# A 3x3 L1-distance layer on one core: the corner tap of each group is added by an on-chip transfer instead of a VectorE max-and-add, and the chunk is written out

## The chip, the cores and the metric

One core of one Trainium2 chip. The metric is the device time of one execution in microseconds (us), here the median of three runs. The profile is of one further execution.

## The reference, cut to what matters

The program is a convolution block (two rounds of a shift convolution, an "adder" convolution and a batch norm) and, after it, a token block (linear attention and a mixture of experts). The change touches the adder convolution alone, and that is where nearly all of the time goes:

```python
def adder_conv(x, w):        # x [32, 128, 28, 28], w [128, 128, 3, 3]
    p = patches(x, 3x3, pad 1)                       # [N, 128*9, 784]
    for each output channel c:
        out[c] = -sum_k |p[:, k, :] - w[c, k]|       # k over 128 input channels x 9 taps
```

It is called twice (layer 1 and layer 2) on 32 images.

## The kernel before

**The work.** Each layer handles the 32 images in 8 chunks of 4 images. A chunk is a tensor y of 128 partitions (input channels) by 112 rows by 28 columns. For every output channel and every one of the 9 taps, the shifted window of y (a "tile", 128 partitions by 2916, 3024 or 3136 elements; corner taps are the smallest, the middle tap the largest) goes through one elementwise operation with the weight, and TensorE sums it over partitions and taps. The 128 output channels are 4 groups of 32, and the loop runs over 32 channels per group: one "channel" below means one output channel in each of the 4 groups.

**Who makes the tiles.** |y-w| is made by ScalarE (`activation Abs`, line 488), or written as 2 max(y,w) - y - w, where VectorE makes max(y,w) (`tensor_scalar max`, line 405) and the rest comes from plane sums that open the accumulation. In the table `CHANNEL`, "a" is a ScalarE tile, "v" a VectorE tile and "m" a merged one: VectorE makes the max of a side tap, then adds the max of a corner tap on top of it in place with `scalar_tensor_tensor` (line 415), so that TensorE reads two taps in one pass. So a channel has 8 "quads" (4 tiles, one per group) for 9 taps, with 4 merged tiles in it, one per quad at most: 15 ScalarE tiles and 17 VectorE tiles, 4 of these followed by a max-and-add.

**TensorE.** A quad (line 600) is 7 banks by 4 groups: 28 matmuls in the program and 56 in the trace, where each fp32 matmul stands as two. The weight is `pick`, 128x32 with one column of -1 or -2, and the four groups use four different 32-column strips. The last matmul of a quad raises `quads_done`.

**Rings.** ScalarE writes into a ring of 5 tile slots, VectorE into one of 6. Before a tile is made its engine waits for `quads_done` of the quad that read that slot's former tile (`freed_by`), and each engine makes its tiles strictly in the order of its plan (`ACT_PLAN`, `DVE_PLAN`). TensorE waits for both engines' tile counts before each quad.

**Loops and helpers.** A chunk runs as 8 steps of 4 channels, in a hardware loop. [...] The shift convolution of the next chunk ("piece", line 559, 9 matmuls in the program) is put at the head of steps 1 to 7, and its result is copied to the other y (line 467). At a chunk's end ("turn") the 7 sums are copied out of PSUM (lines 422 and 496), SyncE stores them, and TensorE opens the next chunk's sums (line 611). DMAs are all issued by SyncE; GpSimd issues none.

Of the kernel before, what the change touches and what calls it, by code (L numbers as in the profile page):

```python
# [5 lines left out]
F32 = mybir.dt.float32  # L6
# [5 lines left out]
C = 128  # L12
# [14 lines left out]
JS = 4  # L27
STEPS = PER_GROUP // JS
ACT_SLOTS, DVE_SLOTS = 5, 6
# [6 lines left out]
MERGED = ((N, NW), (WEST, SW), (EAST, NE), (S, SE))  # L36
# [16 lines left out]
PIECE_AT, SUM_AT = 20, 45  # L53
SUM_QUAD = 16
SUM_ROW = 32

# [11 lines left out]
def plan():  # L68

    quads, act, dve = [], [], []  # L70
    first, last = [], []
    for p in range(JS):
        first.append(len(quads))
        for taps, makers in CHANNEL:
            q, quad = len(quads), []
            for g, (tap, maker) in enumerate(zip(taps, makers)):
                tiles = act if maker == "a" else dve
                corner = MERGED[g][1] if maker == "m" else None
                assert maker != "m" or tap == MERGED[g][0]
                quad.append((len(tiles), maker, p, tap))  # L80
                tiles.append((q, p, g, tap, corner))
            quads.append(quad)
        last.append(len(quads) - 1)
        for g in range(GROUPS):
            seen = [quad[g][3] for quad in quads[first[p]:]] + [MERGED[g][1]]
            assert sorted(seen) == list(range(TAPS))
    return quads, act, dve, first, last


QUAD_PLAN, ACT_PLAN, DVE_PLAN, FIRST_QUAD, LAST_QUAD = plan()  # L90
QUADS = len(QUAD_PLAN)
ACT_TILES, DVE_TILES = len(ACT_PLAN), len(DVE_PLAN)
DVE_BASES = sum(corner is not None for _, _, _, _, corner in DVE_PLAN)


def first_of(tiles, p):

    return min(n for n, tile in enumerate(tiles) if tile[1] == p)
# [28 lines left out]

def adder_layer(nc, name, chunks, load_chunk, norm, w_shift, w_add, store, stats_out):
# [4 lines left out]
    with ctx:  # L133
# [7 lines left out]
        dve_ring = sb("dve_ring", [C, DVE_SLOTS, PIX])  # L141
        y = [sb(f"y{i}", [C, ROWS, W]) for i in range(2)]
# [3 lines left out]
        w_now = sb("w_now", [C, JS, GROUPS, TAPS])  # L146
        strip = sb("strip", [C, 2, 2 * PER_GROUP - 1])
        pick = sb("pick", [C, JS, 2, PER_GROUP])
# [40 lines left out]
        staged = sem("staged")  # L189
        act_tiles = sem("act_tiles")  # L190
        dve_tiles = sem("dve_tiles")
        dve_base = sem("dve_base")
        quads_done = sem("quads_done")
        act_kept = sem("act_kept")
# [9 lines left out]
        N_CLEARED = 16  # L204
# [15 lines left out]
        def within(tile, base, tap):  # L220

            (b0, _), (d0, _) = rows_within(base), cols_within(base)
            (r0, r1), (c0, c1) = rows_within(tap), cols_within(tap)
            return tile[:, r0 - b0:r1 - b0, c0 - d0:c1 - d0]
# [13 lines left out]
        def piece_in(tap, row0):  # L238
            c0, c1 = cols_within(tap)
            left = tap % 3 - 1  # L240
            if isinstance(row0, int):
                return xin[:, row0 + tap // 3 * IMGS:row0 + tap // 3 * IMGS + BANK_ROWS, c0 + left:c1 + left]
            return xin[:, bass.ds(row0 + tap // 3 * IMGS, BANK_ROWS), c0 + left:c1 + left]
# [32 lines left out]
        def over_steps(eng, first, last, step):  # L276
            with eng.Fori(first, last) as jj:
                step(jj)
# [44 lines left out]
        def _(pool):  # L323
# [16 lines left out]
            pool.memset(w_now[:], 0.0).then_inc(cleared, 1)  # L340
            pool.wait_ge(cleared, N_CLEARED)
            pool.wait_ge(weights_in, 32)

            def stage(c, jj):
                for p in range(JS):

                    pool.wait_ge(quads_done, (c * STEPS + jj) * QUADS + LAST_QUAD[p] + 1)
                    pool.sem_inc(passed, 1)
                    j = jj * JS + p
                    pool.tensor_copy(w_now[:, p, :, :], wadd[:, :, bass.ds(j, 1), :].rearrange("p g o t -> p g (o t)"))\  # L350
                        .then_inc(staged, 1)
                    for s in range(2):
                        pool.tensor_copy(pick[:, p, s, :], strip[:, s, bass.ds(PER_GROUP - 1 - j, PER_GROUP)])\  # L353
                            .then_inc(staged, 1)

            def chunk_help(c, parity, more):
                stage(c, 0)
                over_steps(pool, 1, STEPS, lambda jj: stage(c, jj))

            over_chunks(pool, chunk_help)  # L360

        @block.vector
        def _(dve):
# [26 lines left out]
            def body(c, parity, jj, results_out=None):  # L390
                u = c * STEPS + jj
                bases = 0
                for q in range(QUADS):
                    merged = None
                    mine = [t for t in range(DVE_TILES) if DVE_PLAN[t][0] == q]
                    for t in sorted(mine, key=lambda t: DVE_PLAN[t][4] is None):
                        _, p, g, tap, corner = DVE_PLAN[t]
                        if t == DVE_AHEAD and results_out:
                            results_out()
                        if t == first_of(DVE_PLAN, p):  # L400
                            dve.wait_ge(staged, u * (3 * JS) + 3 * (p + 1))
                        tile = tile_of(dve_ring, DVE_SLOT[t], tap)
                        w = w_now[:, p, g, tap:tap + 1]
                        dve.wait_ge(quads_done, u * QUADS + QUADS + freed_by(DVE_BEFORE[t], DVE_PLAN))
                        made = dve.tensor_scalar(tile, window(y[parity], tap), w, None, ALU.max)  # L405
                        if corner is None:
                            made.then_inc(dve_tiles, 1)
                        else:
                            made.then_inc(dve_base, 1)
                            bases += 1  # L410
                            merged = within(tile, tap, corner), p, g, corner
                    if merged:
                        part, p, g, corner = merged
                        dve.wait_ge(dve_base, u * DVE_BASES + bases)
                        dve.scalar_tensor_tensor(part, window(y[parity], corner), w_now[:, p, g, corner:corner + 1], part,  # L415
                                                 ALU.max, ALU.add).then_inc(dve_tiles, 1)

            def results(c):
                dve.wait_ge(quads_done, (c + 1) * STEPS * QUADS + QUADS)
# [17 lines left out]
            def first():  # L437
                y_whole(0)
                body(0, 0, 0)
# [1050 lines left out]
```

## Time and profile before

| | |
|---|---|
| median of three runs | 24596.36 us (24592.78 to 24604.76) |
| the profiled execution's own time | 24622.52 us |
| its span, first to last instruction | 24620.8 us |
| mean granted TensorE clock | 0.984 of full speed |
| TensorE, VectorE, ScalarE busy | 94%, 91%, 87% of the span |

The span starts with the weights of layer 1; layer 1's quads begin at 109 us, layer 2's end at 23037.5 us, and the token block takes the rest. The sum below is made against the span of 24620.8 us; the profiled execution is 26 us above the median.

How to read it: busy times of engines overlap, so shares don't add up. A row with "<-" at its end tells what the idle time of the engine ended with. A matmul's duration is longer than its place in the pipe, so TensorE's pace is read from the start of one round of matmuls to the start of the next.

### The profile page before, as it was taken

What the parts mean: (1) busy time and instruction counts of PE and PEld (TensorE: products, weight loads), DVE (VectorE), ACT (ScalarE), POOL (GpSimd) and SP (SyncE); (2) the same over time, 40 slices, a digit from 0 to 9 for tenths busy, and PEclk for the clock granted to TensorE, in tenths of its full rate; (3) what the DMA queues carried; (4) which work ended last, traced back from release to release, by engine and by line L of the source; (5) the groups of instructions that cost most, each with busy time, mean ns of one, the idle gap of its engine ahead of it and who ended that gap; (6) DMA issues with size and microseconds to landing.
All of it is one profiled execution on the core that took longest, in us unless ns stands there. A gap on an engine that the chain in (4) does not pass through costs nothing. (4 is left out here: it accounts for less than half of the span.)

```text
span 24620.8 us, 534882 instructions
## 1 busy us (share of the span) xinstructions
PE 23263.6 (94%) x239444; PEld 9571.9 (39%) x239444; DVE 22405.4 (91%) x14754; ACT 21480.3 (87%) x9419; POOL 8696.0 (35%) x1719
## 2 busy tenths in 40 slices
PE   9999999999999999998999999999999999999888
PEld 3333333333333333333333333333333333333466
DVE  8999999999999999998999999999999999999766
ACT  7989999898999989997999999999999999999533
POOL 3333333433333343353333334333333334355100
PEclk9999999999999999999999999999999999999999
DMA  0000000000000000000000000000000000000100
GB/s 9 2 7 2 4 4 2 7 2 7 2 4 4 2 7 1 4 2 11 2 2 7 2 7 2 4 4 2 7 2 7 2 4 4 2 4 2 18 25 24
DMA packets 264951, 130.05 MB, mean 5 GB/s; under 512 B 246504, under 2 KB 247792, under 8 KB 260720
## 3 DMA queue, kind: packets, MB, share of 16 engines
q1 hardware_dynamic: 262768, 95.01, 2.7%
q8 instruction: 2094, 34.31, 0.6%
q14 instruction: 89, 0.73, 0.0%
HBM read 54.56 MB, written 38.54 MB: 4 GB/s over the span
## 5 line engine op out<-in xcount | busy, mean ns | idle before, releaser
L488 ACT ACTIVATE l_act_ring<-l_y,l_w_now 128x3024 f32<-128x3024 f32 (+2 forms) x7680 | 20772.7, 2792 | 1792.2 <-PE l_psum L600 1787.8
L600 PE MATMUL l_psum<-l_dve_ring,l_pick 128*32 128x448 f32 (+2 forms) x121856 | 20809.2, 523 | 467.4 <-DVE l_dve_ring L415 463.6
L600 PE MATMUL l_psum<-l_act_ring,l_pick 128*32 128x448 f32 (+2 forms) x107520 | 20792.8, 525 | 242.5 <-DVE l_dve_ring L415 242.5
L405 DVE TENSOR_SCALAR l_dve_ring<-l_y,l_w_now 128x3024 f32<-128x3024 f32 (+2 forms) x8704 | 14953.9, 1772 | 1595.5 <-PE l_psum L600 1495.9
L350 POOL COPY l_w_now<-l_wadd 128x36 f32 (+1 forms) x512 | 7045.7, 13761 | 14116.0 <-PE l_psum L600 14115.2
L600 PEld LDWEIGHTS l_psum<-l_act_ring,l_pick 128*32 128x32 f32 x107520 | 6840.0, 110 | 7307.3 <-issue 6081.9
L600 PEld LDWEIGHTS l_psum<-l_dve_ring,l_pick 128*32 128x32 f32 x121856 | 6940.8, 110 | 6095.3 <-issue 4870.0
L415 DVE SCALAR_TENSOR_TENSOR l_dve_ring<-l_y,l_w_now,l_dve_ring 128x2916 f32<-128x2916 f32 x2048 | 6653.5, 3249 | 0.0
L353 POOL COPY l_pick<-l_strip 128x32 f32 (+1 forms) x1024 | 1543.8, 1535 | 0.0
L559 PE MATMUL l_psum<-l_xin,l_wq 128*128 (+2 forms) x2016 | 824.4, 567 | 283.1 <-issue 156.6
L559 PEld LDWEIGHTS l_psum<-l_xin,l_wq 128*128 128x128 f32 x2016 | 399.5, 202 | 714.5 <-issue 714.3
L1182 ACT ACTIVATE t_scaled<-t_psum,t_gate 112x128 f32<-112x128 f32 x896 | 256.3, 370 | 397.8 <-PE t_psum L1309 397.8
L1080 DVE SCALAR_TENSOR_TENSOR t_t<-t_psum,t_gate,t_t 112x128 f32<-112x128 f32 x896 | 313.5, 350 | 305.6 <-PE t_psum L1309 281.7
L1309 PE MATMUL t_psum<-t_w_expert,t_norm_b_ch 128*112 128x512 f32 x896 | 445.1, 620 | 91.8 <-ACT t_scaled L1182 61.2
L913 POOL TENSOR_SCALAR t_var_b<-t_mv_b 112x7 f32<-112x7 f32 x32 | 8.0, 249 | 1315.9 <-DVE t_mv_b L951 1315.9
L1320 PE MATMUL t_psum<-t_ident,t_scaled 112*128 112x112 f32 x1792 | 267.9, 294 | 0.0
L611 PE MATMUL l_psum<-l_planes,l_planes_w 18*128 18x448 f32 x224 | 166.2, 915 | 87.1 <-DVE l_xin L422 58.1
L1320 PEld LDWEIGHTS t_psum<-t_ident,t_scaled 112*128 112x128 f32 x1792 | 227.1, 199 | 25.5 <-issue 3.2
L1309 PEld LDWEIGHTS t_psum<-t_w_expert,t_norm_b_ch 128*112 128x112 f32 x896 | 142.8, 179 | 223.5 <-issue 148.7
L1141 ACT COPY t_t_tok<-t_psum 112x896 f32<-112x896 f32 x32 | 29.0, 906 | 176.9 <-PE t_psum L1238 176.9
L1146 ACT COPY t_out_ch<-t_psum 128x448 f32<-128x448 f32 x64 | 28.0, 489 | 130.3 <-PE t_psum L1322 130.3
L521 ACT ACTIVATE l_y<-l_psum 128x448 f32<-128x448 f32 x14 | 7.6, 544 | 146.6 <-PE l_psum L559 146.6
(146 smaller groups left out, 3141.6 us busy)
## 6 DMA issues: line engine op xcount, KB each, us to landing
l_xin<-x SPq DMA_DIRECT2D x32, 392.0 KB, 7.5
kept<-l_xin SPq DMA_DIRECT2D x8, 1568.0 KB, 5.1
l_xin<-kept SPq DMA_DIRECT2D x8, 1568.0 KB, 6.6
kept<-l_xin SPq DMA_DIRECT2D x32, 392.0 KB, 19.0
t_conv_in<-kept SPq DMA_DIRECT2D x32, 392.0 KB, 3.4
t_x_in<-x SPq DMA_DIRECT2D x32, 392.0 KB, 3.9
out<-t_out_ch SPq DMA_DIRECT2D x32, 392.0 KB, 2.4
l_act_ring<-w_shift SPq DMA_DIRECT2D x2, 576.0 KB, 3.7
```

The lines of the kernel that those rows point to most:

```text
L350: pool.tensor_copy(w_now[:, p, :, :], wadd[:, :, bass.ds(j, 1), :].rearrange("p g o t -> p g (o t)"))\
L353: pool.tensor_copy(pick[:, p, s, :], strip[:, s, bass.ds(PER_GROUP - 1 - j, PER_GROUP)])\
L405: made = dve.tensor_scalar(tile, window(y[parity], tap), w, None, ALU.max)
L415: dve.scalar_tensor_tensor(part, window(y[parity], corner), w_now[:, p, g, corner:corner + 1], part, ALU.max, ALU.add).then_inc(dve_tiles, 1)
L488: act.activation(tile_of(act_ring, ACT_SLOT[t], tap), window(y[parity], tap), ACT.Abs, bias=w_now[:, p, g, tap:tap + 1], scale=-1.0).then_ ...
L559: last = pe.matmul(piece_out(ps, tap), wq[:, tap, :], piece_in(tap, row0), start=(tap == MID), stop=(tap == SE), skip_group_check=True)
L600: last = pe.matmul(bank_out(g, tap, b), pick[:, p, 0 if maker == "a" else 1, :], bank_in(tile, tap, b), start=False, stop=False, skip_grou ...
L611: pe.matmul(dist[:, b, :], planes_w[:, :], planes[0:2 * TAPS, b * BANK_PIX:(b + 1) * BANK_PIX], start=True, stop=False, skip_group_check=True)
L1080: dve.scalar_tensor_tensor(t3[:, t, :], psum[0:TT, EXPERTS + 1, (e - ACT_E) * C:(e - ACT_E + 1) * C], gate[:, t, e:e + 1], src[:, t, :], A ...
L1182: last = act.activation(scaled[:, t, e, :], psum[0:TT, EXPERTS, e * C:(e + 1) * C], ACT.Identity, bias=0.0, scale=gate[:, t, e:e + 1])
L1309: pe.matmul(psum[0:TT, EXPERTS + half, :], norm_b_ch[:, cols(t)], w_expert[:, half * PER_BANK * C:(half + 1) * PER_BANK * C], start=True, ...
L1320: pe.matmul(ch_tile(B67, t), scaled[:, t, e, :], ident[0:TT, 0:TT], start=False, stop=False)
```

## The change

The chunk is written out: no loop over steps, so a channel's weights and `pick` columns are read straight from `wadd` and `strip`, and GpSimd stages nothing. The merged tiles are now two per quad, in the WEST quad (groups 0 and 1, with the corner NW) and in the EAST quad (groups 2 and 3, with NE). VectorE makes the corner's max into one of two `corners` buffers, then the side tile's max into its ring slot; GpSimd waits for both and issues a DMA from SBUF to SBUF that adds the corner onto the tile (`accum_op=ALU.add`); TensorE waits for that DMA before the quad. Merged tiles stand in VectorE's order one and a half quads ahead of their use (`EARLY`). VectorE's ring has 5 slots in place of 6. A channel has 14 ScalarE tiles, 18 VectorE tiles and 4 corners. The next chunk's piece is spread, one tap per two or three quads. At a chunk's end each bank is copied when its own last matmul is done (`bank_done`). Both layers share one statistics buffer.

```diff
-ACT_SLOTS, DVE_SLOTS = 5, 6
+ACT_SLOTS, DVE_SLOTS, CORNER_SLOTS = 5, 5, 2
-MERGED = ((N, NW), (WEST, SW), (EAST, NE), (S, SE))
+MERGED = ((WEST, NW), (WEST, NW), (EAST, NE), (EAST, NE))
 CHANNEL = (
-    ((N, N, N, N), "mvaa"),
-    ((MID, MID, MID, MID), "avav"),
-    ((WEST, WEST, WEST, WEST), "amva"),
-    ((SW, SE, SW, SW), "vaav"),
-    ((EAST, EAST, EAST, EAST), "vama"),
-    ((SE, NE, SE, NE), "vava"),
-    ((S, S, S, S), "aavm"),
-    ((NE, NW, NW, NW), "avvv"),
+    ((N, N, N, N), "vaav"),
+    ((MID, MID, MID, MID), "avva"),
+    ((WEST, WEST, WEST, WEST), "mmaa"),
+    ((NE, NE, NW, NW), "vava"),
+    ((SW, SW, SW, SW), "avav"),
+    ((EAST, EAST, EAST, EAST), "aamm"),
+    ((S, S, S, S), "vavv"),
+    ((SE, SE, SE, SE), "avvv"),
 )
+EARLY = 1
+FIRST_PIECE, PIECE_EVERY = 20, 32
+TAP_AT = tuple(5 * n // 2 for n in range(TAPS))
+    dve.sort(key=lambda tile: tile[0] if tile[4] is None else tile[0] - EARLY - 0.5)
...
-            def stage(c, jj):
...
+            def merges(c, parity, more):
+                for n, t in enumerate(MERGES):
+                    _, j, g, tap, corner = DVE_PLAN[t]
+                    pool.wait_ge(corner_made, c * len(MERGES) + n + 1)
                     pool.sem_inc(passed, 1)
+                    pool.wait_ge(dve_tiles, c * DVE_TILES + t + 1)
+                    pool.sem_inc(passed, 1)
+                    pool.dma_start(corner_part(dve_ring, DVE_SLOT[t], tap, corner),
+                                   corners[:, n % CORNER_SLOTS, :].rearrange("p (k x) -> p k x", k=2), accum_op=ALU.add,
+                                   max_dma_last_dim=HALF_CORNER * 4).then_inc(merged[n % CORNER_SLOTS], 16)
...
+            def corner_tile(c, parity, n):
+                _, j, g, _, corner = DVE_PLAN[MERGES[n]]
+                slot, before = n % CORNER_SLOTS, n // CORNER_SLOTS
+                dve.wait_ge(merged[slot], 16 * (c * PER_SLOT + before))
+                dve.tensor_scalar(corners[:, slot, :].rearrange("p (r w) -> p r w", w=W - 1), window(y[parity], corner),
+                                  w_of(g, j, corner), None, ALU.max).then_inc(corner_made, 1)
+
+            def tiles(c, parity, first, last, results_out=None):
+                for t in range(first, last):
+                    _, j, g, tap, corner = DVE_PLAN[t]
...
+                    if corner is not None:
+                        corner_tile(c, parity, MERGES.index(t))
+                    dve.wait_ge(quads_done, c * QUADS + QUADS + freed_by(DVE_BEFORE[t], DVE_PLAN))
+                    dve.tensor_scalar(tile_of(dve_ring, DVE_SLOT[t], tap), window(y[parity], tap), w_of(g, j, tap), None,
+                                      ALU.max).then_inc(dve_tiles, 1)
...
-            def quads(c, parity, more, jj):
...
+            def quads(c, parity, more, first, last):
+                for q in range(first, last):
+                    if more:
+                        for n in range(TAPS):
+                            if piece_of(q, TAP_AT[n]) is not None:
+                                next_piece(c, piece_of(q, TAP_AT[n]), n)
...
+                    pe.wait_ge(dve_tiles, c * DVE_TILES + made_by(q))
+                    for g, (t, maker, j, tap) in enumerate(QUAD_PLAN[q]):
+                        if maker == "m":
+                            n = MERGES.index(t)
+                            pe.wait_ge(merged[n % CORNER_SLOTS], 16 * (c * PER_SLOT + n // CORNER_SLOTS + 1))
...
+                        if q == QUADS - 1 and b < BANKS - 1:
+                            done.then_inc(bank_done, 1)
+                    done.then_inc(quads_done, 1)
```

The 18 VectorE tiles of a channel in their new order, numbered 0 to 17, each with the quad that reads it (q0 to q7 are the lines of `CHANNEL`) and the quad whose end frees its slot, as `plan`, `slot_plan` and `freed_by` give them (′ is the channel before; with 5 slots it is the quad that read the tile five places earlier):

```
tile   0   1   2c  3c  4   5   6   7   8c  9c  10  11  12  13  14  15  16  17
read   q0  q0  q2  q2  q1  q1  q3  q3  q5  q5  q4  q4  q6  q6  q6  q7  q7  q7
freed  q6' q6' q7' q7' q7' q0  q0  q2  q2  q1  q1  q3  q3  q5  q5  q4  q4  q6
```

Here c marks a merged tile, before which VectorE makes its corner. The table is for a channel in mid-chunk; the place in the ring shifts from channel to channel, the distances don't.

## Rows read from the trace of the kernel before

**Rows 1.** The page: span, and busy time of each engine.

```profile
span 24620.8 us, 534882 instructions
PE 23263.6 (94%) x239444; PEld 9571.9 (39%) x239444; DVE 22405.4 (91%) x14754; ACT 21480.3 (87%) x9419; POOL 8696.0 (35%) x1719
```

**Rows 2.** Layer 1's last chunk: busy PE, PEld, DVE, ACT, POOL; then clock, DMA.

```profile
10500.00:11400.00 900.00, 856.05 (x9460) 333.92 (x9456) 875.29 (x445) 852.68 (x317) 517.56 (x63) 1.00 0.01 2
```

**Rows 3.** Groups of instructions by form, same stretch: busy us, mean ns, idle before.

```profile
L488 ACT ACTIVATE l_act_ring<-l_y,l_w_now 128x3024 f32<-128x3024 f32 x170 | 471.9, 2809 | 40.1 <-PE l_psum L600 40.1
...
L405 DVE TENSOR_SCALAR l_dve_ring<-l_y,l_w_now 128x3024 f32<-128x3024 f32 x169 | 295.7, 1788 | 24.7 <-PE l_psum L600 24.7
...
L415 DVE SCALAR_TENSOR_TENSOR l_dve_ring<-l_y,l_w_now,l_dve_ring 128x2916 f32<-128x2916 f32 x84 | 272.9, 3248 | 0.0
L405 DVE TENSOR_SCALAR l_dve_ring<-l_y,l_w_now 128x2916 f32<-128x2916 f32 x150 | 252.5, 1731 | 0.0
...
L405 DVE TENSOR_SCALAR l_dve_ring<-l_y,l_w_now 128x3136 f32<-128x3136 f32 x42 | 75.8, 1846 | 0.0
```

**Rows 4.** Who waited for whom, same stretch: us in total, times, longest.

```profile
PE l_psum L600 <- DVE l_dve_ring L415: 42.0, 30, 1.9
DVE l_dve_ring L405 <- PE l_psum L600: 24.7, 21, 2.1
PE l_psum L600 <- POOL l_w_now L350: 1.9, 1, 1.9
```

**Rows 5.** TensorE in order of time across a quad's end: start, us.

```profile
10502.78 0.55 PE L600 MATMUL l_psum<-l_act_ring,l_pick 128*32 128x448 f32 x2
...
10503.16 0.55 PE L600 MATMUL l_psum<-l_act_ring,l_pick 128*32 128x448 f32 x2
...
10504.19 0.45 PE L600 MATMUL l_psum<-l_act_ring,l_pick 128*32 128x336 f32 x2
...
10504.47 0.44 PE L600 MATMUL l_psum<-l_act_ring,l_pick 128*32 128x324 f32 x1
...
10505.02 0.53 PE L600 MATMUL l_psum<-l_act_ring,l_pick 128*32 128x432 f32 x1
...
10505.38 0.53 PE L600 MATMUL l_psum<-l_act_ring,l_pick 128*32 128x432 f32 x1
...
10511.44 0.48 PE L600 MATMUL l_psum<-l_dve_ring,l_pick 128*32 128x336 f32 x2 [1.89 <-DVE l_dve_ring L415]
```

**Rows 6.** VectorE in order of time over the same quads.

```profile
10504.72 3.50 DVE L405 TENSOR_SCALAR l_dve_ring<-l_y,l_w_now 128x3024 f32<-128x3024 f32 x2 [0.46 <-PE l_psum L600]
10508.14 3.25 DVE L415 SCALAR_TENSOR_TENSOR l_dve_ring<-l_y,l_w_now,l_dve_ring 128x2916 f32<-128x2916 f32 x1
```

**Rows 7.** DMA of one store, 7282 to 7290 us, and its landing.

```profile
q1 hardware_dynamic: 144, 1.61, 47.3%
...
kept<-l_xin SPq DMA_DIRECT2D x1, 1568.0 KB, 5.1
```

**Rows 8.** GpSimd copies and VectorE in order of time near 5620 us.

```profile
5620.46 0.36 POOL L353 COPY l_pick<-l_strip 128x32 f32 x2
5620.76 1.72 POOL L350 COPY l_w_now<-l_wadd 128x36 f32 x1
...
5620.62 1.79 DVE L405 TENSOR_SCALAR l_dve_ring<-l_y,l_w_now 128x3024 f32<-128x3024 f32 x1 [0.17 <-PE l_psum L600]
```

**Rows 9.** Stretches during and after TensorE waits, columns as in rows 2.

```profile
1894.20:1896.50 2.30, 0.00 (x0) 0.00 (x1) 2.30 (x2) 2.30 (x2) 2.04 (x2) 0.97 0.00 0
1896.50:1899.80 3.30, 3.29 (x5) 1.71 (x6) 3.30 (x3) 1.26 (x1) 3.10 (x2) 0.50 0.02 5
...
1716.40:1722.40 6.00, 6.00 (x9) 2.88 (x10) 2.62 (x1) 0.00 (x0) 0.00 (x0) 0.51 0.00 0
```

**Rows 10.** The page: the pieces, and the fetching of instructions.

```profile
L559 PE MATMUL l_psum<-l_xin,l_wq 128*128 (+2 forms) x2016 | 824.4, 567 | 283.1 <-issue 156.6
...
q8 instruction: 2094, 34.31, 0.6%
```

More of the change, by code:

```diff
@@ L70, in plan @@
     quads, act, dve = [], [], []
-    first, last = [], []
-    for p in range(JS):
-        first.append(len(quads))
+    for j in range(PER_GROUP):
         for taps, makers in CHANNEL:
@@ L218, in tile_of, with corner_part @@
             return ring[:, slot, 0:(r1 - r0) * (c1 - c0)].rearrange("p (r w) -> p r w", w=c1 - c0)
[L220 to L224, printed above, removed]
+        def corner_part(ring, slot, base, tap):
+            (b0, _), (r0, r1) = rows_within(base), rows_within(tap)
+            return ring[:, slot, (r0 - b0) * (W - 1):(r1 - b0) * (W - 1)].rearrange("p (k x) -> p k x", k=2)
         def bank_rows(tap, b):
@@ L274, in through_chunks, with pick, w_of @@
             finish(chunks - 1)
-        def over_steps(eng, first, last, step):
-            with eng.Fori(first, last) as jj:
-                step(jj)
+        def pick(j, by_max):
+            return strip[:, by_max, PER_GROUP - 1 - j:2 * PER_GROUP - 1 - j]
+        def w_of(g, j, tap):
+            return wadd[:, g, j, tap:tap + 1]
         block = ctx.enter_context(nc.Block())
@@ L388, in _ @@
             dve.wait_ge(edge_in, 16 * EDGE_DMAS)
[L390 to L416, printed above, removed]
@@ new lines, in tiles @@
+            def tiles(c, parity, more, first, last, results_out=None):
+                for q in range(first, last):
+                    if more:
+                        if q == NORM_AT:
+                            normalise(c + 1)
+                        if piece_of(q, KEEP_AT) is not None:
+                            keep_piece(c, parity, piece_of(q, KEEP_AT))
+                        if piece_of(q, KEEP_SUM_AT) is not None:
+                            keep_sum(c, piece_of(q, KEEP_SUM_AT))
+                    for t in range(ACT_TILES):
+                        if ACT_PLAN[t][0] != q:
+                            continue
+                        _, j, g, tap, _ = ACT_PLAN[t]
+                        if t == ACT_AHEAD and results_out:
+                            results_out()
+                        act.wait_ge(quads_done, c * QUADS + QUADS + freed_by(ACT_BEFORE[t], ACT_PLAN))
+                        act.activation(tile_of(act_ring, ACT_SLOT[t], tap), window(y[parity], tap), ACT.Abs,
+                                       bias=w_of(g, j, tap), scale=-1.0).then_inc(act_tiles, 1)
@@ L587, in quads, with next_piece @@
-            def quads(c, parity, more, jj):
-                u = c * STEPS + jj
-                for q, quad in enumerate(QUAD_PLAN):
-                    for p in range(JS):
-                        if q == FIRST_QUAD[p]:
-                            pe.wait_ge(staged, u * (3 * JS) + 3 * (p + 1))
-                    if q == SUM_QUAD and more:
-                        next_sum(c, parity, jj)
-                    pe.wait_ge(act_tiles, u * ACT_TILES + sum(t[0] <= q for t in ACT_PLAN))
-                    pe.wait_ge(dve_tiles, u * DVE_TILES + sum(t[0] <= q for t in DVE_PLAN))
+            def next_piece(c, k, n):
+                tap = (MID,) + tuple(t for t in range(TAPS) if t != MID)
+                if n == 0:
+                    input_ready(c + 1)
+                    pe.wait_ge(sum_kept, BANKS * (c + 1) + k)
+                last = pe.matmul(piece_out(piece_ps, tap[n]), wq[:, tap[n], :], piece_in(tap[n], k * BANK_ROWS), start=(n == 0),
+                                 stop=(n == TAPS - 1), skip_group_check=True)
+                if n == TAPS - 1:
+                    last.then_inc(piece_done, 1)
@@ L597, in quads @@
                     for b in range(BANKS):
[L598 removed]
+                        for g, (t, maker, j, tap) in enumerate(QUAD_PLAN[q]):
                             tile = tile_of(act_ring, ACT_SLOT[t], tap) if maker == "a" else tile_of(dve_ring, DVE_SLOT[t], tap)
[L600 to L601 removed]
```

159 lines of the change are left out of this document (66 added, 93 removed).

## The prediction, made before any run of the changed kernel

> **What bounds the kernel now.** I read the page first. TensorE, VectorE and ScalarE are all near 90% [rows 1], so no share of the whole run names the bound. The stretch view of a chunk without pieces does: there VectorE works 875 of 900 us, and TensorE 856 [rows 2]. The stretch holds 9460 matmuls; 448 make a channel, so a channel takes 900 x 448 / 9460 = 42.6 us. The waits agree: TensorE waits 42.0 us for the max-and-add, VectorE gets 24.7 us of waits back from TensorE [rows 4]. So VectorE binds by a little, and the other two are close behind.
>
> A channel's floor on TensorE comes from rounds of four matmuls: 0.375 us for 448 columns, 0.36 for 432, 0.28 for the shortened banks [rows 5]. A quad is 14 rounds: 5.25 us for the middle tap, 5.04 for WEST and EAST, 5.06 for N and S (12 x 0.375 + 2 x 0.28), 4.88 for a corner tap (12 x 0.36 + 2 x 0.28). Eight quads sum to 40.1 us.
>
> **What the change removes.** Four max-and-adds of 3.25 us per channel go; four corners and one more tile of 1.73 to 1.79 us come [rows 3]. Two tiles of 3024 elements end after 3.50 us, where 2 x 1.79 would be 3.58: they overlap by 0.08, so one follows another after 1.71 us, and by the same overlap after 1.65 (2916) and 1.76 (3136) [rows 3, 6]. VectorE then has 9 x 1.71 + 2 x 1.76 + 11 x 1.65 = 37.1 us of work per channel. ScalarE loses one tile of about 2.8 us of 15 [rows 3]. By work alone TensorE's 40.1 us would bind.
>
> **What it adds: order.** The work is not free to spread. The table of the change says which quad must end before a VectorE tile may be made, and several tiles are freed by the very quad ahead of their reader. Each such place is a round trip. Two handoffs have a price in the trace: VectorE starts at 10504.72, 0.25 us after TensorE could go on at 10504.47 [rows 5, 6]; TensorE starts at 10511.44, 0.05 us after the max-and-add that started at 10508.14 and took 3.25, which with the 0.08 us is 0.13 us [rows 5, 6]. I walk through one channel in three parts, each from the moment its zero names.
>
> Part A, zero at the end of the last q7. Tiles 2 and 3 wait for that q7. VectorE makes tile 2 by 0.25 + 1.71 = 1.96, the next corner by 3.61, tile 3 by 5.32, tiles 4 and 5 (MID) by 7.08 and 8.84; 5 also needs q0, which ends at 5.06. So q1 starts at 8.97, a wait of 3.9 us, and ends at 14.2.
>
> Part B, zero at the end of q2. Tile 7 waits for q2: q3 starts at 0.25 + 1.65 + 0.13 = 2.03 and ends at 6.91. VectorE goes on with corner 3.55, tile 8 at 5.26, corner 6.91, tile 9 at 8.62, tiles 10 and 11 by 11.92. So q4 starts at 12.05, a wait of 5.1 us, and ends at 16.9.
>
> Part C, zero at the end of q5. Tiles 13 and 14 both wait for q5: q6 starts at 0.25 + 3.42 + 0.13 = 3.8 and ends at 8.86. Tile 17 waits for q6: q7 starts at 10.89 and ends at 15.8.
>
> If the transfers cost nothing more, q2 follows q1 (A is 14.2 + 5.04 = 19.3), q5 follows q4 (B is 16.9 + 5.04 = 22.0), and a channel takes 19.3 + 22.0 + 15.8 = 57.0 us. **The ring alone makes it slower than 42.6.**
>
> **What it adds: the transfers.** The kernel before has no DMA that accumulates and none from GpSimd. The nearest is a plain store: 47.3% of 8 us is 3.78 us of work on all 16 engines, and it lands after 5.1, so 1.3 us lie outside; I take 1.4 [rows 7]. A corner is 128 x 2916 x 4 = 1.49 MB against 1.61, so one pass is 3.5 us. An accumulation reads two streams for each one it writes. The bounds are one pass (3.5 us, the second read beside the first) and three passes one after another (10.5 us); I take two, 7.0 us, as the row counts what one stream in and one out take together. GpSimd's issue is bounded by its copies: 0.2 us in a gap of VectorE (two in 0.36), 1.7 us beside a VectorE tile [rows 8]; I take the middle, 1.0.
>
> In A the first DMA may go at 2.04 (tile 2's end). Both are done at 2.04 + 1.0 + 2 x 7.0 + 1.4 = 18.4; the second tile is ready before the first DMA ends, so it only queues. q1 ended at 14.2, so q2 waits 4.3 us, starts at 18.5, ends at 23.5. In B the first goes at 5.34, both are done at 21.7, q5 waits 4.9 us and ends at 26.8. The channel is 23.5 + 26.8 + 15.8 = 66.1 us. While TensorE waits, q2's or q5's 56 matmuls and all behind stand; VectorE soon stands too, its slots unfreed. GpSimd's queue holds only later merges. VectorE's own wait for a corner buffer (the DMA two places back) costs nothing: the quad that needed that DMA is past.
>
> **What it adds: the clock.** TensorE idled 2.3 us and then ran 3.3 us at 0.50, the lower level (1.2 of 2.4 GHz); after a longer wait it still worked 6.0 us at 0.51 [rows 9]. So a wait costs some 1.65 to 3.0 us of lost pace. Per channel five waits are 3.8 us or longer. The slow stretches after the waits at q1 and q4 are covered by the transfers still running; those after q2, q5 and q6 are not. I add 3 x 1.65 = 5.0 us; the bounds are 0 and 3 x 3.0 = 9. Channel: 71.1 us.
>
> **The small edits.** GpSimd's staging copies go: TensorE waited for one once in 900 us, 1.9 us [rows 4], so this is nothing. Pieces are spread over quads: 824.4 us of matmuls, 14 of 16 of them beside quads, 721 us [rows 10]; now they fall into waits, so they come off the rest. The bank-wise end of a chunk and the shared statistics touch 16 chunk ends and are put at nothing beside 512 channels; either way they would shift the sum by less than the clock term. SP's queue keeps its DMAs. Written out or looped, 34.31 MB over 534882 instructions is 64 bytes for each one executed [rows 1, 10], so fetching doesn't grow; should a fetch come late behind the accumulations, it falls into the same waits. I put it at nothing.
>
> **The sum.** There are 512 channels (2 layers, 8 chunks, 32). Before, 512 x 42.6 = 21,820 us, so 2,800 of the span of 24,620.8 are the rest (weights, pieces, turns, tokens). After: 2,800 - 721 = 2,080, and 512 x 71.1 = 36,400: 38,480 against that span. The profiled execution took 24,622.5, 26 us over the median, so I say 38,450 us.
>
> **The port.** A GpSimd copy beside VectorE's tiles takes one VectorE tile's time, 1.72 against 0.18 us [rows 8]: it gets in when the tile ends. The Trainium skill (SBUF — State Buffer, section "SBUF: two separate sides") has a rule against this change: VectorE, in a mode that uses both its ports, holds the port that GpSimd needs, so the descriptors of a GpSimd DMA aren't written meanwhile, and a DMA of about 620 ns alone took about 3100. The trace agrees on the lock for copies; no run here shows it for a DMA. By that page's figure an issue would cost 2.5 us more, an estimate, the channel 5 us and the run some 2,560 us more.
>
> **The rivals.**
> - *Transfers hidden.* If one pass is right, both DMAs of A are done by 5.40 + 1.0 + 3.5 + 1.4 = 11.3, before q1 ends, those of B by 14.6. Then 57.0 us, 512 x 57.0 + 2,080 = 31,260; with 5.0 us of clock 33,800. For it: the DMA engines are 1% busy [rows 2]. Against: an accumulation has to read twice. 15%.
> - *GpSimd locked out.* An issue needs several accesses, each waiting for a VectorE tile's end. With four, 4 x 1.72 = 6.9 us in place of 1.0, twice per channel: 77.9 us without the clock, 41,960; with it 44,500. For it: the copies. Against: VectorE stands often in this order, which opens the port. 14%.
> - *Three passes.* 7 us more per pair, 80.1 us, 43,090, with the clock 45,650. 12%.
> - *Faster.* The order doesn't bind, because the slots come free earlier than the table says. Then TensorE's 40.1 us decide: 512 x 40.1 + 2,800 = 23,330. The point from which it decides is 2.5 us of waits per channel; the table gives 57.0 - 40.1 = 16.9 without any transfer. For it: every engine's work shrinks. 5%.
> - *No change.* A balance of these within 0.2%, which is about 49 us and what a measurement can tell: 2%.
>
> **How the numbers follow.** The forecast, two passes, keeps 52%; its own range is 64.5 us (issue 0.2) without clock, 35,100, to 76.7 (issue 1.8, clock 9), 41,350. The range for 8 in 10 takes in the hidden transfers, the lock and three passes with the clock: 31,000 to 46,000 us. It leaves out the last two rivals, 7%, and what lies beyond its own ends. Faster 0.05, same 0.02, slower 0.93.
>
> **What would show it.** Right: VectorE busy below 65% in a chunk, its waits for TensorE's quads more than ten times as long in a chunk as now; TensorE waiting at q1, q3, q4, q6 and q7 for VectorE's line, at q2 and q5 for the DMA; granted clock well under 1; landing of the accumulations 9 us alone and about 16 for the second of a pair. Wrong: a channel under 57 us breaks the walk through the ring; no wait at q2 and q5 breaks the transfer's price; long GpSimd issues with landings short after them would be the lock.

## The result, and the profile after

The changed kernel takes **42,550.18 us** (median of four runs, 42,539.76 to 42,553.77) against 24,600.56 us for the kernel before (four runs beside them). The ratio is 1.7296, with a 95% interval of 1.7266 to 1.7326. The direction and the range of the prediction held; the number, 38,450, was 4,100 us too low and lies below the result by more than the forecast's own range allowed (its upper end was 41,350).

The page of the changed kernel, the span and the busy times of the engines (compare [rows 1]):

```profile
span 42552.0 us, 533794 instructions
PE 29074.2 (68%) x239456; PEld 9898.8 (23%) x239456; DVE 20569.6 (48%) x15266; ACT 20457.5 (48%) x8907; POOL 3264.9 (8%) x2229
```

VectorE's work fell by 1,840 us and its share fell from 91% to 48%: no engine limits the kernel by its work any more. TensorE has as many matmuls as before, yet is busy 5,800 us longer. It is the same work at a lower pace; the mean granted clock is 0.845, where it was 0.984.

A stretch of 900 us in layer 1's last chunk, where no pieces run, as in [rows 2], then one channel and its parts, from the end of one q7 to the end of the next (busy PE, PEld, DVE, ACT, POOL; then granted clock, DMA share, GB/s):

```profile
19200.00:20100.00 900.00, 591.62 (x5172) 209.70 (x5164) 442.02 (x256) 441.33 (x161) 67.92 (x46) 0.85 0.43 76
...
20004.25:20082.61 78.36, 51.70 (x453) 18.26 (x449) 37.99 (x22) 38.53 (x14) 5.62 (x4) 0.85 0.44 77
20009.50:20013.64 4.14, 0.01 (x2) 0.03 (x1) 4.14 (x4) 4.07 (x2) 1.49 (x1) 1.00 1.03 180
20013.64:20020.85 7.21, 7.16 (x56) 2.62 (x56) 1.50 (x1) 1.37 (x1) 0.00 (x0) 0.76 1.03 181
20020.85:20025.88 5.03, 0.01 (x1) 0.04 (x2) 0.00 (x0) 5.02 (x2) 0.00 (x0) 0.83 0.84 148
20025.88:20033.50 7.62, 7.62 (x56) 2.42 (x56) 0.00 (x0) 0.33 (x1) 0.00 (x0) 0.66 0.01 2
20033.50:20035.63 2.13, 0.18 (x4) 0.03 (x1) 1.88 (x2) 1.88 (x1) 0.00 (x0) 1.00 0.00 0
20035.63:20040.74 5.11, 5.10 (x56) 2.05 (x56) 5.11 (x4) 3.56 (x2) 1.32 (x1) 1.00 0.00 0
20040.74:20045.97 5.23, 0.00 (x1) 0.03 (x2) 5.23 (x4) 5.17 (x2) 1.44 (x2) 0.88 0.94 166
20045.97:20053.80 7.83, 7.82 (x56) 2.44 (x56) 1.55 (x1) 0.35 (x1) 0.00 (x0) 0.65 1.05 186
20053.80:20058.41 4.61, 0.00 (x0) 0.03 (x1) 0.00 (x0) 4.55 (x2) 0.00 (x0) 0.99 0.82 143
20058.41:20065.13 6.72, 6.72 (x56) 2.16 (x56) 0.00 (x0) 0.88 (x1) 0.00 (x0) 0.75 0.01 2
20065.13:20069.03 3.90, 0.19 (x4) 0.03 (x1) 3.65 (x3) 3.65 (x2) 0.00 (x0) 0.94 0.00 0
20069.03:20075.57 6.54, 6.54 (x56) 2.11 (x56) 3.15 (x2) 1.97 (x1) 0.00 (x0) 0.77 0.00 0
20077.70:20082.61 4.91, 4.91 (x57) 2.21 (x61) 4.91 (x3) 1.03 (x1) 0.00 (x0) 1.00 0.01 3
```

This table is the whole result. A row with 56 matmuls is a quad; a row of nearly none is TensorE standing. It stands ahead of q1, q2, q3, q4, q5, q6 and (20075.57 to 20077.70, no row) q7. In two of these seven waits, ahead of q2 and q5, VectorE is idle and the DMA engines are at work (0.84 and 0.82). Five quads, q1, q2, q4, q5 and q6, ran at a clock of 0.65 to 0.77, that is partly at the lower level of 1.2 GHz, for 6.5 to 7.8 us instead of the 5 us of q3.

Who waited for whom, in the 900 us (compare [rows 4]):

```profile
DVE l_dve_ring L414 <- PE l_psum L611: 467.7, 47, 19.0
...
PE l_psum L611 <- DVE l_dve_ring L414: 196.2, 58, 5.2
PE l_psum L611 <- DMA l_dve_ring<-l_corners: 89.5, 18, 5.8
```

VectorE's waits for quads are 19 times those of [rows 4], TensorE's for VectorE 4.7 times, and the DMA has entered as a third party.

VectorE over the same channel in order of time (compare [rows 6]):

```profile
20004.50 1.80 DVE L414 TENSOR_SCALAR l_dve_ring<-l_y,l_wadd 128x3024 f32<-128x3024 f32 x1 [0.25 <-PE l_psum L611]
20006.21 1.73 DVE L403 TENSOR_SCALAR l_corners<-l_y,l_wadd 128x2916 f32<-128x2916 f32 x1
20007.85 7.28 DVE L414 TENSOR_SCALAR l_dve_ring<-l_y,l_wadd 128x3024 f32<-128x3024 f32 x4
20033.75 1.74 DVE L414 TENSOR_SCALAR l_dve_ring<-l_y,l_wadd 128x2916 f32<-128x2916 f32 x1 [18.61 <-PE l_psum L611]
```

The run of VectorE stops at 20015.13, since every slot of the ring waits for a quad, and nothing is made for 18.61 us. The first line shows the ring's handoff: 0.25 us after q7's end, the very price taken from [rows 5, 6].

The first two of GpSimd's four issues in that channel, and the landing of all 2,048 of the run (compare [rows 7, 8]):

```profile
20006.88 1.38 POOL L365 DMA_DIRECT2D l_dve_ring<-l_corners  x1 [40.79 <-DVE l_dve_ring L414]
20010.39 1.49 POOL L365 DMA_DIRECT2D l_dve_ring<-l_corners  x1 [2.14 <-DVE l_dve_ring L414]
```

```profile
q0 software_dynamic: 557056, 3057.78, 40.8%
...
l_dve_ring<-l_corners POOLq DMA_DIRECT2D x2048, 1458.0 KB, 14.7
```

All 16 DMA engines worked 40.8% of 42,552 us for 2,048 transfers, about 8.5 us for each. In the packets' records the first pair of this channel runs from its first packet to the end of its last in 16.57 us, 8.3 us for each; the middle one of all pairs takes 16.59. A packet of 5,832 bytes takes 528 ns in the mean.

### The profile page after: what moved, and what is told of

It is laid out like the page before. It is cut to its first block and busy times, and to the rows that moved or that the text cites. A ratio compares the mean times of both kernels' runs of the same rounds, so it can differ in the third digit from the quotient of the medians.

```text
span 42552.0 us, 533794 instructions
## 1 busy us (share of the span) xinstructions
PE 29074.2 (68%) x239456; PEld 9898.8 (23%) x239456; DVE 20569.6 (48%) x15266; ACT 20457.5 (48%) x8907; POOL 3264.9 (8%) x2229
## 3 DMA queue, kind: packets, MB, share of 16 engines
q0 software_dynamic: 557056, 3057.78, 40.8%
## 5 line engine op out<-in xcount | busy, mean ns | idle before, releaser
L611 PE MATMUL l_psum<-l_act_ring,l_strip 128*32 128x448 f32 (+2 forms) x100352 | 26515.7, 630 | 7753.9 <-DVE l_dve_ring L414 5283.9
L611 PE MATMUL l_psum<-l_dve_ring,l_strip 128*32 128x448 f32 (+2 forms) x129024 | 26521.8, 620 | 5290.8 <-DMA l_dve_ring<-l_corners 2699.5
L490 ACT ACTIVATE l_act_ring<-l_y,l_wadd 128x3024 f32<-128x3024 f32 (+2 forms) x7168 | 19746.3, 2793 | 20773.4 <-PE l_psum L611 20755.1
L414 DVE TENSOR_SCALAR l_dve_ring<-l_y,l_wadd 128x3024 f32<-128x3024 f32 (+2 forms) x9216 | 16199.9, 1807 | 21380.6 <-PE l_psum L611 21282.5
L611 PEld LDWEIGHTS l_psum<-l_act_ring,l_strip 128*32 128x32 f32 x100352 | 7672.8, 128 | 17199.0 <-issue 12250.9
L611 PEld LDWEIGHTS l_psum<-l_dve_ring,l_strip 128*32 128x32 f32 x129024 | 7859.0, 127 | 13839.1 <-issue 10457.9
L365 POOL DMA_DIRECT2D l_dve_ring<-l_corners x2048 | 3122.8, 1526 | 37741.2 <-DVE l_dve_ring L414 37007.5
L403 DVE TENSOR_SCALAR l_corners<-l_y,l_wadd 128x2916 f32<-128x2916 f32 x2048 | 3550.5, 1734 | 0.0
L584 PE MATMUL l_psum<-l_xin,l_wq 128*128 128x432 f32 (+1 forms) x1764 | 883.3, 582 | 0.0
L1262 PE MATMUL t_psum<-t_norm_a_ch,t_w_qkv 128*128 128x448 f32 (+1 forms) x256 | 149.1, 752 | 1.0 <-ACT t_norm_a_ch L1154 1.0
```

Source lines behind the costliest of these rows:

```text
L365: pool.dma_start(corner_part(dve_ring, DVE_SLOT[t], tap, corner), corners[:, n % CORNER_SLOTS, :].rearrange("p (k x) -> p k x", k=2), accu ...
L403: dve.tensor_scalar(corners[:, slot, :].rearrange("p (r w) -> p r w", w=W - 1), window(y[parity], corner), w_of(g, j, corner), None, ALU.m ...
L414: dve.tensor_scalar(tile_of(dve_ring, DVE_SLOT[t], tap), window(y[parity], tap), w_of(g, j, tap), None, ALU.max).then_inc(dve_tiles, 1)
L490: act.activation(tile_of(act_ring, ACT_SLOT[t], tap), window(y[parity], tap), ACT.Abs, bias=w_of(g, j, tap), scale=-1.0).then_inc(act_tile ...
L584: last = pe.matmul(piece_out(piece_ps, tap[n]), wq[:, tap[n], :], piece_in(tap[n], k * BANK_ROWS), start=(n == 0), stop=(n == TAPS - 1), s ...
L611: done = pe.matmul(bank_out(g, tap, b), pick(j, 0 if maker == "a" else 1), bank_in(tile, tap, b), start=False, stop=False, skip_group_chec ...
```

## The experiments

The prediction laid the loss on two things: the order of the ring, and the transfers on the path. Each diff is against the changed kernel, except where the text names another. The first three kernels and the one with the plain copy stand beside a run of before of 24,612.53 us, the others beside 24,604 to 24,608. A time given with a ratio is the median of four runs; the others are single runs.

**No transfer at all.**

```diff
-            over_chunks(pool, merges)
...
-                dve.wait_ge(merged[slot], 16 * (c * PER_SLOT + before))
...
-                        if maker == "m":
-                            n = MERGES.index(t)
-                            pe.wait_ge(merged[n % CORNER_SLOTS], 16 * (c * PER_SLOT + n // CORNER_SLOTS + 1))
```

> The changed kernel with the accumulating transfers left out, and with them TensorE's and VectorE's waits for them; the corner is still made but is not added, so one tap of each group is missing from the sum. Order and ring stay. My theory (three costs per channel: ring waits 17 us, transfers about 9 to 12 us, clock about 6 us): the waits at q1, q3, q4, q6, q7 stay as they are, q2 and q5 start at once, a channel takes 57 us and with lower clock after three long waits about 62, so some 33,800 us (31,300 to 35,000). Rival (the transfers are the whole loss, the ring order costs nothing by itself): 42 to 43 us per channel, about 24,000 us.

Measured: 33,751.2 us, clock 0.914. So half of the loss is there without any DMA, and it has the size that the walk through the ring plus the clock gave (33,800). That the two agree within 50 us is in part luck: from the first matmul of a chunk's first quad to the last of its last, a channel takes 61.4 us in most of the 14 chunks with pieces and 65.1 in the two without, where 62 was charged. The waits are those of the walk in the chunks without pieces (3.8, 2.0, 4.9, 3.7 and 2.0 us); there the slow quads cost 8 us in place of 5. A stretch with pieces, then one without:

```profile
9000.00:9900.00 900.00, 692.32 (x6720) 226.55 (x6712) 556.89 (x328) 575.43 (x218) 0.00 (x0) 0.94 0.01 1
...
15000.00:15900.00 900.00, 673.09 (x6236) 241.05 (x6228) 520.02 (x307) 533.35 (x195) 0.00 (x0) 0.84 0.00 1
```

The waits of its whole execution:

```profile
DVE l_dve_ring L412 <- PE l_psum L605: 12796.6, 2064, 20.2
ACT l_act_ring L488 <- PE l_psum L605: 12087.1, 3152, 20.5
PE l_psum L605 <- DVE l_dve_ring L412: 7468.0, 2574, 5.4
```

In the changed kernel the third line, TensorE waiting for VectorE's line, is 7,760.6 us in 2,574 waits: the transfers left it almost as it was and added theirs.

**Transfers, but the merged tiles made in their turn.**

```diff
-EARLY = 1
+EARLY = 0
```

> EARLY = 0: merged tiles are made just before their own quad, the transfers stay. My theory: the ring waits nearly vanish (2 us left), but each pair of transfers is then fully in TensorE's way, about 15 us twice per channel; the sum is about the same, 78 us per channel, 41,000 to 43,500 us, with the waits moved from VectorE's line to the DMA. Rival (the early place costs nothing and only wins lead): the pair loses 10 us of lead twice, some 98 us per channel and 52,000 us.

Measured: 42,424.17 us, clock 0.805.

```profile
DVE l_dve_ring L414 <- PE l_psum L611: 21168.4, 2364, 25.5
...
PE l_psum L611 <- DMA l_dve_ring<-l_corners: 15266.7, 1024, 22.5
...
PE l_psum L611 <- DVE l_dve_ring L414: 1052.4, 542, 3.6
```

TensorE's waits have changed places. For VectorE it waits 1,052 us instead of 7,760; for the DMA 15,267 us instead of 5,162, 14.9 us ahead of each of the 1,024 quads that read merged tiles.

**In turn, and no transfer**: both edits.

> EARLY = 0 and no transfers, the corner again not added. My theory: 44.5 us per channel, 24,400 to 25,200 us, so the early place of the merged tiles alone costs some 9,000 us against the run without transfers in the early order. Rival (the ring order costs nothing, or 5 slots are too few in any order): the same time as the run without transfers.

Measured: 24,941.52 us, clock 0.987. The four kernels make a table:

| | merged tiles a quad and a half ahead | in their turn |
|---|---|---|
| with transfers | 42,550 | 42,424 |
| without | 33,751 | 24,942 |

The order alone costs 8,810 us (lower row), the transfers alone 17,483 us (right column). Together they cost no more than the transfers alone. Making the tiles early takes 10,100 us off TensorE's wait for the DMA, and pays for it with 6,700 us of waits for VectorE and, by the page, with 3,330 us more of matmul time (29,074.2 us busy against 25,744.5) for the same matmuls: the waits are more in number, and the quads after them run at the lower clock. In 19,200 to 20,100 us the granted clock is 0.81 while TensorE works with the early order, and 0.90 in turn; the mean of the whole run is lower in turn (0.805 against 0.845) only because it takes in the waits of some 15 us, in which the clock falls to 0.65 in the mean. So the early order is no help in a ring of five.

**A plain copy in place of the accumulation.**

```diff
-                                   corners[:, n % CORNER_SLOTS, :].rearrange("p (k x) -> p k x", k=2), accum_op=ALU.add,
+                                   corners[:, n % CORNER_SLOTS, :].rearrange("p (k x) -> p k x", k=2),
```

> The same transfers as plain copies, from the same queue with the same bytes and descriptors; the corner replaces part of the tile in place of being added. My theory (a transfer is dear because an accumulation reads twice): a 5832-byte packet takes about 0.22 us in place of 0.53, both transfers of a pair are done before q2 and q5 could start, and the time is within 1,000 us of the run without transfers, about 33,800 us. Rival (GpSimd's issue or the port it shares with VectorE is the price): landing stays over 12 us and the time near 41,000 to 42,500 us. Second rival (ring order costs nothing): under 26,000 us.

Measured: 34,561.28 us, 810 us over the kernel without transfers.

```profile
q0 software_dynamic: 557056, 3057.78, 30.3%
...
l_dve_ring<-l_corners POOLq DMA_DIRECT2D x2048, 1458.0 KB, 9.1
```

30.3% of 34,559.5 us is 5.1 us of all 16 engines for each copy (10.7 us for the middle one of the pairs in the packets' records), with 319 ns a packet in the mean: about half of the packets take some 0.24 us, the others some 0.40. I had expected 0.22 us.

**The same copy, to HBM.** The diff is against the kernel with the plain copy.

```diff
-                    pool.dma_start(corner_part(dve_ring, DVE_SLOT[t], tap, corner),
+                    pool.dma_start(aside[n % CORNER_SLOTS].rearrange("p (k x) -> p k x", k=2),
```

> The kernel with plain copies in place of accumulations, but with each copy's destination moved from VectorE's ring to a scratch buffer in HBM: the same 1.49 MB, the same queue of GpSimd's, the same packets of 5,832 bytes. The corners are left out of the result. The prediction priced one pass at 3.5 us by a store of outputs to HBM; a plain copy from SBUF to SBUF on this queue was measured at 5.3 us. Theory (it is the destination in SBUF that makes the pass dearer than the store): 3.5 to 3.9 us a copy, a pair in 7.0 to 7.8 us, packets of about 0.22 us; TensorE waits some 3 us less at q2 and at q5, but e2's copies already wait little there, so the time is 33,700 to 34,600 us. Rival (it is GpSimd's queue, whose packets are made while it runs): a pair in 10.6 us as before, packets at 0.26 us, 34,560 us within 200.

Measured: 33,923.27 us.

```profile
q0 software_dynamic: 557056, 3057.78, 22.2%
...
l_aside<-l_corners POOLq DMA_DIRECT2D x2048, 1458.0 KB, 6.6
```

22.2% of 33,921.5 us is 3.7 us for each copy, 229 ns a packet, on GpSimd's queue, where the store of [rows 7] gives 3.5 for as many bytes. So the queue costs at most 0.2 us, the destination in SBUF costs 1.4 to 1.6 us a pass, and accumulating costs 3.0 to 3.4 us more.

**The accumulation in smaller packets.**

```diff
-                                   max_dma_last_dim=HALF_CORNER * 4).then_inc(merged[n % CORNER_SLOTS], 16)
+                                   max_dma_last_dim=HALF_CORNER * 2).then_inc(merged[n % CORNER_SLOTS], 16)
```

> The changed kernel, with each accumulating transfer written as 2,916-byte rows where it had 5,832-byte ones: as many bytes in twice as many packets. The whole of the computation is kept. Theory (an accumulation is paid by the byte): a packet takes about 0.26 us, a transfer 8.3 us as before, and the time is within 400 us of the changed kernel's 42,550. Rival (an accumulation is paid by the packet, a round trip for each): a packet stays near 0.5 us, a transfer takes up to 16.5 us, and with two in a row ahead of q2 and of q5 the channel is 15 to 33 us longer: 50,000 to 60,000 us.

Measured: 44,139.93 us, which neither theory gave.

```profile
q0 software_dynamic: 1081344, 3057.78, 40.7%
```

```profile
L365 POOL DMA_DIRECT2D l_dve_ring<-l_corners x2048 | 6533.7, 3195 | 35904.3 <-DVE l_dve_ring L414 35483.9 <-issue 420.4
```

The transfer is paid by the byte, as the theory had it: a packet takes 273 ns where one of twice the size took 528, and 40.7% of 44,138 us is 8.8 us for each against 8.5. What I left out is GpSimd's issue, 3,195 ns where it was 1,526. Two of them per channel lie ahead of a quad, so 512 x 2 x 1.67 = 1,710 us; 1,590 more were measured. So part of the fixed price is paid by the packet, on GpSimd.

**The chunk written out, without transfers.** VectorE keeps its max-and-add, its six slots and the old table of quads. Two things go along with it. The max-and-add now follows its side tile at once; in the kernel before it came after the quad's other VectorE tiles (two tiles, then the max-and-add, in [rows 6]). And the ring's plan now runs over the whole chunk: in the steps of four channels, 20 of 68 tiles took the slot of the tile five places earlier, as if the ring had five slots; written out, 10 of 544 do.

```diff
-ACT_SLOTS, DVE_SLOTS, CORNER_SLOTS = 5, 5, 2
+ACT_SLOTS, DVE_SLOTS = 5, 6
-MERGED = ((WEST, NW), (WEST, NW), (EAST, NE), (EAST, NE))
+MERGED = ((N, NW), (WEST, SW), (EAST, NE), (S, SE))
...
+                        dve.scalar_tensor_tensor(part, window(y[parity], corner), w_of(g, j, corner), part,
+                                                 ALU.max, ALU.add).then_inc(dve_tiles, 1)
```

> The written-out chunk alone: its order of quads and its halves, with VectorE's max-and-add of the kernel before, VectorE's ring of six slots as before, and no transfer and no corner buffer. The whole of the computation is kept. Theory (the loss is the transfers and the shorter ring that makes place for their corner buffers, and nothing in writing the chunk out costs): TensorE stays the bound at 40.1 us a channel, with about 1.7 to 2.5 us of the pauses that the kernel before had, so 41.8 to 42.6 us a channel, 23,500 to 24,000 us, granted clock 0.97 or more, TensorE's waits for VectorE's line under 300 us. Rival (the written-out order or its eight halves that belong to no quad whole cost time by themselves): over 25,000 us, with waits at the halves.

Measured: 23,858.46 us, ratio to before 0.9693 (0.9677 to 0.971), clock 0.987. **This version beats both kernels.** 600 us of its layer 1's last chunk:

```profile
10050.00:10650.00 600.00, 580.23 (x6436) 267.78 (x6430) 597.98 (x302) 580.77 (x216) 0.00 (x0) 1.00 0.01 1
```

A channel takes 600 x 448 / 6436 = 41.8 us, 0.8 less than before; VectorE hardly pauses. My expectation had the time right but not the bound in such a chunk, which is VectorE. In its whole execution TensorE waits 110.6 us for VectorE's line (before, 706.1 for the max-and-add). Over the whole of the two chunks without pieces a channel takes 41.9 us, 0.8 to 0.9 less than before; in the others 42.6 to 42.9, some 1.5 less, so the rest of the gain lies where the pieces are. What the spread pieces, the end of GpSimd's copies into `w_now` and `pick`, the ring's plan and the place of the max-and-add give each, these runs do not tell.

**One merge of four by transfer, with a slot of its own, made four quads ahead.** The order of quads is N, MID, the two mixed corner quads, EAST, NE/NW, WEST, S; "t" marks the transferred tile.

```diff
+    ((WEST, WEST, WEST, WEST), "atva"),
...
+OWN_LEAD = 4
...
+        own = sb("own", [C, 1, ROWS * (W - 1)])
+        corners = sb("corners", [C, (ROWS - IMGS) * (W - 1)])
```

> One merge of the four is left to the accumulating transfer, but its tile has a slot of its own outside VectorE's ring, and corner and tile are made four quads ahead of their use; the other three are max-and-adds again; ring of five slots; order of quads rearranged. The whole of the computation is kept. Theory (the transfer costs nothing by itself; what costs is that its 9 to 15 us lie between VectorE's tile and TensorE inside a ring of five): a lone transfer lands some 11.5 us after its tile, four quads are about 20 us, so it is hidden: 23,500 to 24,000 us, granted clock 0.97 or more, TensorE waits for a transfer under 100 us in all. Rival (while it runs a transfer takes something from the engines: SBUF's bandwidth, GpSimd's share of VectorE's port): tiles and eviction are longer beside the transfer, 25,000 us or more.

Measured: 23,929.88 us, ratio 0.9724 (0.9708 to 0.9741), clock 0.986. TensorE's waits list no transfer. 600 us of the same chunk, then GpSimd and VectorE in order of time:

```profile
10050.00:10650.00 600.00, 594.65 (x6576) 273.30 (x6572) 590.82 (x309) 594.82 (x221) 110.72 (x15) 1.00 0.20 36
```

```profile
10027.25 1.74 DVE L412 TENSOR_SCALAR l_corners<-l_y,l_wadd 128x2916 f32<-128x2916 f32 x1
10028.90 1.79 DVE L415 TENSOR_SCALAR l_own<-l_y,l_wadd 128x3024 f32<-128x3024 f32 x1
10030.60 8.38 DVE L428 TENSOR_SCALAR l_dve_ring<-l_y,l_wadd 128x2916 f32<-128x2916 f32 x5
10039.02 3.26 DVE L435 SCALAR_TENSOR_TENSOR l_dve_ring<-l_y,l_wadd,l_dve_ring 128x2916 f32<-128x2916 f32 x1
...
10031.27 8.03 POOL L374 DMA_DIRECT2D l_own<-l_corners  x1 [32.83 <-DVE l_own L415]
10072.13 8.03 POOL L374 DMA_DIRECT2D l_own<-l_corners  x1 [32.83 <-DVE l_own L415]
```

The issues are 40.86 us apart, so a channel takes 40.9 us here, 0.9 less than in the written-out kernel, and TensorE and ScalarE are now the busiest, with 594.65 and 594.82 of 600. That is what the transfer was meant to give. The middle one of the landings is 14.9 us, not the 11.5 expected, and each still comes at least 4.5 us before its quad. But over the whole run this version is 71 us behind the written-out one. Only 2 of the 16 chunks are without pieces; in the others TensorE has the pieces to do as well and is the bound in both versions (1,199.9 us of 1,200 from 3,000 us on), and a channel takes 42.9 to 43.1 us here against 42.6 to 42.9. TensorE waits 177.3 us for VectorE's tiles in the whole execution, 67 more than in the written-out kernel. That is of the size of the 71; that it is their cause is not shown.

**The same with that tile back on VectorE.** The diff is against the kernel above; the slot of its own goes too.

```diff
-    ((WEST, WEST, WEST, WEST), "atva"),
+    ((WEST, WEST, WEST, WEST), "amva"),
```

> The kernel with the slot of its own, but that tile too takes its corner by VectorE's max-and-add and stands in the ring of five; nothing is transferred. The whole of the computation is kept. Theory: what the transfer takes off VectorE is real once it is hidden. Here VectorE has one max-and-add more and one quad's tiles more to wait for in a ring of five: about 46 us a channel, 25,600 us (24,800 to 26,300), some 2,000 us more than with the slot of its own. Rival (the order of the quads alone makes the time, and the transfer neither helps nor hurts): within 300 us of the kernel with the slot of its own.

Measured: 25,951.31 us, ratio 1.0543 (1.0526 to 1.0561), clock 0.983, 2,021 us over its partner. TensorE's waits for VectorE's tiles, first with the slot of its own, then without:

```profile
PE l_psum L632 <- DVE l_dve_ring L428: 177.3, 150, 4.9
```

```profile
PE l_psum L590 <- DVE l_dve_ring L390: 1896.4, 1459, 5.1
```

The pair changes two things at once, the transfer and the sixth slot, so it does not show that the hidden transfer earns the 2,021 us. The written-out kernel, with six slots and no transfer, is as fast as the partner, which speaks for the slot; six slots in this order with no transfer were not run.

## Why the prediction was right, and where it was off

**The ring.** Right, within half a microsecond at each wait. By the channel above, q1 starts 9.4 us after q7's end (the walk said 8.97), q3 2.1 after q2's (2.03), q4 12.5 (12.05), q6 3.9 after q5's (3.8), q7 2.1 after q6's (2.03). The kernel without transfers confirms it by its waits, and less by its time (33,751 against 33,800), as told there. It needed no price that the trace of before didn't have: a tile 1.71 us later than the last, a handoff of 0.25 and one of 0.13.

**The transfers.** The step that failed in size is "I take two, 7.0 us". One pass was taken from a store to HBM, and that pass is nearly right (3.7 us in the copy to HBM). But a pass into SBUF is 5.1 to 5.3 us, and accumulating makes it 8.3, about 1.6 such passes. The fixed part, 1.0 + 1.4, measures 3.0: the issue begins 0.58 us after the tile's end, the first packet follows 1.96 us after that, and TensorE starts 0.48 us after the last. So q2 starts at 2.04 + 0.58 + 1.96 + 16.57 + 0.48 = 21.6 us after q7's end, where I said 18.5, and the row agrees (20025.88 against 20004.25). q5 starts 24.9 us after q2's end, where I said 21.8. The two are 6.2 us a channel, 3,190 us of the 4,070 by which the span exceeds the 38,480 of the sum. The bounds, 3.5 and 10.5, held the value. The landings were 10.7 us for the first of a pair and 15.3 for the second; I had said 9 and 16. The second figure is no hit: by the sum (18.4 less 2.04) my 16 counted from the first issue, and the landing is counted from the second, 3.5 us later. From the first issue the pair lands after 18.9 us.

**The clock.** Right in place, a little small. I charged the slow quads that no transfer covers, q2, q5 and q6, with 1.65 us each. They took 7.62, 6.72 and 6.54 us where full speed is 5.04, 5.04 and 5.06, so 2.6, 1.7 and 1.5, 5.7 us in all instead of 5.0: another 380 us. q1 and q4 were slow too (0.76 and 0.65) and cost nothing, since TensorE stood for the DMA after them anyway, as predicted.

**The rest.** Right. From the first matmul of a chunk's first quad to the last of its last, the 16 chunks give 79.03 us a channel in the mean, 0.7 more than the one shown here. 512 of them are 40,470 us, which leaves 2,090 of the span, against my 2,080. The pieces fell into the waits, as predicted: a channel takes 78.6 to 79.4 us in the chunks with them and 79.1 in the two without. So the whole miss lies in the channel, 79.0 against 71.1: 6.2 for the transfers, 0.7 for the clock, and 1.0 for handoffs and for channels slower than the one shown, which I don't split.

**The rivals.** Transfers hidden: no, the waits ahead of q2 and q5 are there. Three passes: no, 8.3 us and not 10.5. Faster: no; the slots come free when the table says. GpSimd locked out: not in this kernel, where an issue takes 1,526 ns in the mean and not 6.9 us. Its mechanism does exist, though, as the last section shows.

## What to carry to other kernels

Before an operation is moved to a transfer, walk its ring: the time from the making of the tile to its reading must hold issue, transfer and landing (here 10.7 us alone, 15.3 behind another) with the slots that are left, and a buffer that the transfer needs is a slot that the ring loses. A tile made early in a ring in strict order holds back all tiles behind it; a slot of its own does not. And see first whether the engine relieved is the bound by enough: here one merge of four, moved and hidden, was worth 0.9 us of 41.8 per channel in the two chunks without pieces and nothing in the others, while the written-out chunk gave 3%.

## What the runs showed of the hardware that was not expected

- **One pass into SBUF is dearer than one into HBM**: 1.49 MB from SBUF take 5.1 to 5.3 us into SBUF and 3.7 to 3.8 into HBM, on the same queue with the same packets. About half of the packets into SBUF take as long as those to HBM (some 0.24 us against 0.23), the other half some 0.40; why is open. Accumulating takes 8.3 us, 181 GB/s in the row of the channel, and the packets take the time by their bytes (273 ns for half of the bytes, 528 for the whole).
- **The engines did not disturb the transfers**: a packet of an accumulation takes 523 ns in the mean in the kernel with the slot of its own, where VectorE works 590.8 of 600 us, and 528 in turn, where VectorE works 48% of the span.
- **GpSimd's issue can be locked out, and in one of these kernels it was.** With the slot of its own, 31 of 512 issues took 1.4 us and the others 3.9 to 8.0, 5.9 in their mean; the rows above show one that begins at 10031.27, inside a run of five VectorE tiles, and ends at 10039.30, 0.3 us after the run's end at 10038.98. All 481 of the long ones ended so, at most 0.4 us after the start of a gap in VectorE's run. This one's transfer landed after 17.3 us, still ahead of its quad, so it cost nothing. In the changed kernel 1,897 of 2,048 issues took 1.7 us or less, and the VectorE tile that starts beside one was stretched, in most cases from 1.79 to 1.96 us, which I read as GpSimd getting in between two tiles; beside the issue of a plain copy (1.25 us in the mean) the tile kept its 1.79. Only 14 took 4.8 to 8.3 us, and these ended after a gap too. The Trainium skill (SBUF — State Buffer, section "SBUF: two separate sides") says that VectorE in a mode with two ports and GpSimd lock each other out for a whole instruction; the kernel with the slot of its own agrees in that GpSimd waits, and goes further, as the wait there spans several instructions (8.03 us against tiles of 1.73); the changed kernel mostly does not show it. What decides whether GpSimd gets in between two tiles is open; no run was made for it.
